# A state-space block on one core: sixteen elementwise products change engine, and the last group is ordered anew

### What is the reference?

```python
def _L0_attn_ref(x, W_in, conv_w, conv_b, W_x, W_dt, b_dt, A_log, D, W_out):
    xz = jnp.einsum('blh,ih->bli', x, W_in)
    x_proj, z = jnp.split(xz, 2, axis=-1)
    ...
    x_conv = jax.nn.silu(jnp.transpose(xc, (0, 2, 1)))      # xc: causal convolution of 4 taps
    x_ssm = jnp.einsum('bli,oi->blo', x_conv, W_x)
    ...
    dt = jax.nn.softplus(jnp.einsum('bli,oi->blo', dt_in, W_dt) + b_dt)
    alpha = jax.nn.sigmoid(dt * 0.1)
    B_gate = jax.nn.sigmoid(jnp.mean(Bm, axis=-1, keepdims=True))
    gated = (1.0 - alpha) * B_gate * x_conv
    alpha_c = jnp.clip(alpha, 0.01, 0.99)
    _, h = jax.lax.associative_scan(_linrec_combine, (alpha_c, gated), axis=1)
    C_gate = jax.nn.sigmoid(jnp.mean(Cm, axis=-1, keepdims=True))
    y = h * C_gate + D * x_conv
    y = y * jax.nn.silu(z)
    out = jnp.einsum('bli,hi->blh', y, W_out)
    return out
...
h = _L0_tok_ref(x, ...)                       # Haar wavelets of three levels, gated
h = h + _L0_attn_ref(_layernorm(h), ...)
h = h + _L0_ffn_ref(_layernorm(h), ...)       # quantised 256 -> 1024 -> 256, Gelu between
return h
```

### What does the change do?

GpSimd keeps sixteen of its 32 products, ordered by new waits so that they run beside VectorE's convolutions. The other sixteen are VectorE's: three `inputs` of two tiles each, and ten `outputs` of one tile. Silu of z has one buffer for even and one for odd groups. w2 has a buffer of its own, is loaded earlier, and its maximum is taken earlier. TensorE's last group comes ahead of all mixing, and the rows are mixed in another order with other banks. ScalarE does the decay of the last group's first two tiles between its softplus 1 and 2, with one more change of function table, and quantises w1 before the last group.

```diff
+        w2_raw = sb("w2_raw", HT * SIDE)[:, :]
+        silz_odd = sb("silz_odd", MT * GRP)
-        FIRST = (OB, X0, X0 + 1)
-        LAST = (GB, 2, 3, 4, 5, X0 + 1, OB, X0)
+        FIRST = (OB, X0, X0 + 1, GB)
+        LAST = DZ + FIRST
-        silz = tile(3)
+        silz = [tile(3), silz_odd[:, :]]
+        Y_POOL, Y_LATE = MT + 2, 2
...
-            gate_inputs(1)
-            gate_outputs(0, 0)
-            gate_outputs(0, 1)
-            gate_outputs(1, 0)
-            gate_inputs(2)
-            gate_outputs(1, 1)
-            gate_outputs(2, 0)
-            gate_inputs(3)
-            gate_outputs(2, 1)
-            gate_outputs(3, 0)
-            gate_outputs(3, 1)
+            after_recurrence(MT)
+            gate_inputs(1, 0, 3)
+            after_recurrence(MT + 1)
+            gate_inputs(1, 3, MT)
+            gate_outputs(0, 0, 2)
+            after_recurrence(MT + 2)
+            gate_outputs(0, 2, MT)
+            gate_outputs(1, 0, 1)
+            after_recurrence(MT + 3)
+            gate_inputs(2, 0, 2)
+            gate_outputs(1, 1, 2)
...
+            def last_group(g):
+                gate_rows(g)
+                for m in range(MT):
+                    time_step(g, m)
+                project(1, g, 0)
+                project(1, g, 1)
...
+                mix_first(0)
+                project(1, g, 2)
+                project(1, g, 3)
...
-            for r in range(3):
-                mix_first(r)
-            group(3)
-            pe.wait_ge(gate_ready, GROUPS)
-            turn_maxima(0, 2, GB)
-            for r in range(3, ROWS):
+            last_group(GROUPS - 1)
+            pe.wait_ge(gate_ready, GROUPS)
+            for r in range(1, 4):
                 mix_first(r)
...
+            for r in range(4):
+                pe.wait_ge(silz_ready, 2 * GROUPS - 1 + r // 2)
+                mix_last(r, (0, 1))
+            for r in range(4, ROWS):
+                mix_first(r)
+            for r in range(4):
+                mix_last(r, (2, 3))
+            for r in range(4, ROWS):
+                mix_last(r, range(MT))
...
+                if not nxt:
+                    nc.scalar.preload_act_table_set("silu_and_others")
+                    decay(g, 0, 2)
+                    nc.scalar.preload_act_table_set("softplus")
                 soft_plus(g, 2)
                 soft_plus(g, 3)
                 nc.scalar.preload_act_table_set("silu_and_others")
-                decay(g, 0, 2)
+                if nxt:
+                    decay(g, 0, 2)
...
+            act.wait_ge(w_scale_ready, 1)
+            quantise_weights(0, w1_raw, w1q)
+            group(3)
+            quantise_weights(1, w2_raw, w2q)
+            norm_back(2)
...
+            def inputs(g, m0, k):
+                dve.wait_ge(b_spread, 32 * (g + 1))
+                dve.wait_ge(xcv_ready, 2 * g + (m0 + k + 1) // 2)
...
+                V.tensor_tensor(rec[g % 2][:, c].rearrange("p (m n) -> p m n", m=k),
+                                xcv[g % 2][:, c].rearrange("p (m n) -> p m n", m=k),
+                                gates[:, 0:GRP].unsqueeze(1).broadcast_to([P, k, GRP]), MUL).then_inc(gated_late, k)
+
+            def outputs(g, a, b):
+                for m in range(a, b):
+                    dve.wait_ge(state_out, MT * g + m + 1)
+                    dve.wait_ge(silz_ready, 2 * g + m // 2 + 1)
+                    V.tensor_tensor(y_view(g, m), tokens_view(rec[g % 2], m), tokens_view(silz[g % 2], m), MUL)\
+                        .then_inc(y_late, 1)
...
             recur(1, 2, 1)
+            outputs(1, 2, 3)
             convolve(3, 2)
             convolve(3, 3)
             recur(1, 3, 1)
-            dve.wait_ge(w2_loaded, 16)
-            V.tensor_reduce(amax[:, 1:2], w2_raw, AX.X, MAX, apply_absolute_value=True)\
-                .then_inc(amax_ready, 1)
+            outputs(1, 3, MT)
+            scales(0, 2, OB, s_w, inv_w).then_inc(w_scale_ready, 1)
             recur(2, 0, 2)
-
+            inputs(2, 2, 2)
             recur(2, 2, 1)
+            outputs(2, 0, 2)
             recur(2, 3, 1)
-            add_mixed(2, FIRST * 3, range(3))
+            outputs(2, 2, MT)
+            inputs(3, 0, 2)
             recur(3, 0, 2)
-            row_maximum(0, 2, GB)
-            add_mixed(2, FIRST * 3, (3, 4))
+            inputs(3, 2, 2)
             recur(3, 2, 1)
+            outputs(3, 0, 2)
             recur(3, 3, 1)
-            scales(0, 2, GB, s_w, inv_w).then_inc(w_scale_ready, 1)
-            add_mixed(2, FIRST * 3, (5,))
-            add_mixed(2, FIRST * 3, (6, 7))
+            outputs(3, 2, MT)
+            add_mixed(2, FIRST * 2, range(4))
+            add_mixed(2, FIRST * 2, range(4, ROWS))
             norm(2)
```

More of the change, by code:

```diff
@@ L144, in build @@
         wdt_raw = dtb[1]
-        w2_raw = wave[:, 8192:10240]
         hid = arena[:, 0:HT * NTOK]
         hidq = wave[:, 0:HT * NTOK // 2].bitcast(bf16)
-        wbc = silz[0:STATE, 0:2 * INNER]
+        wbc = silz[0][0:STATE, 0:2 * INNER]
         y = [wave[:, i * MT * TOK:(i + 1) * MT * TOK] for i in range(SETS)]
@@ L206, in build @@
         gated = sem("gated")
+        gated_late = sem("gated_late")
         state_out = sem("state_out")
@@ L209, in build @@
         y_ready = sem("y_ready")
+        y_late = sem("y_late")
         mixed = sem("mixed")
@@ L232, in build, with y_view, tokens_view @@
         block = ctx.enter_context(nc.Block())
+        Y_POOL, Y_LATE = MT + 2, 2
+        def y_view(g, m):
+            v = y[g // GPS][:, m * TOK:(m + 1) * TOK].rearrange("p (r b g) -> p b g r", r=ROWS, b=IMG)
+            return v[:, 2 * (g % GPS):2 * (g % GPS) + 2]
+        def tokens_view(v, m):
+            return v[:, m * GRP:(m + 1) * GRP].rearrange("p (b g r) -> p b g r", b=2, r=ROWS)
         def load_detail(queue, l, src, b):
@@ L269, in _ @@
             sp.dma_start(b2s[:, :], b2_rep[:, :]).then_inc(b2_loaded, 16)
+            sp.dma_start(w2_raw.rearrange("p (k n) -> p k n", k=HT),
+                         w2_t.rearrange("(k p) n -> p k n", p=P)).then_inc(w2_loaded, 16)
             def spread_gates(g):
@@ L272, in spread_gates @@
                 if g >= 1:
-                    sp.wait_ge(gated, MT * g)
+                    sp.wait_ge(gated, min(MT * g, 2 * MT + 2))
+                if g == 3:
+                    sp.wait_ge(gated_late, 2)
                 for h in range(2):
@@ L281, in _ @@
             spread_gates(0)
-            sp.wait_ge(xn_front, 2)
-            sp.dma_start(w2_raw.rearrange("p (k n) -> p k n", k=HT),
-                         w2_t.rearrange("(k p) n -> p k n", p=P)).then_inc(w2_loaded, 16)
             for g in range(1, GROUPS):
@@ L333, in deviations, with gate_inputs @@
                     pool.wait_ge(rstd_ready, 2 * n + h + 1)
-            def gate_inputs(g):
+            def gate_inputs(g, a, b):
                 gate = gates[:, 0:GRP]
                 pool.wait_ge(b_spread, 32 * (g + 1))
-                for m in range(MT):
-                    if m % 2 == 0:
-                        pool.wait_ge(xcv_ready, 2 * g + m // 2 + 1)
+                for m in range(a, b):
+                    pool.wait_ge(xcv_ready, 2 * g + m // 2 + 1)
                     cm = slice(m * GRP, (m + 1) * GRP)
@@ L344, in gate_inputs, with gate_outputs, after_recurrence @@
                         .then_inc(gated, 1)
-            def gate_outputs(g, p):
-                for m in (2 * p, 2 * p + 1):
+            def gate_outputs(g, a, b):
+                for m in range(a, b):
                     pool.wait_ge(state_out, MT * g + m + 1)
[L350 to L357, removed]
+                    pool.wait_ge(silz_ready, 2 * g + m // 2 + 1)
+                    pool.tensor_tensor(out=y_view(g, m), in0=tokens_view(rec[g % 2], m),
+                                       in1=tokens_view(silz[g % 2], m), op=MUL).then_inc(y_ready, 1)
                     pool.wait_ge(y_ready, MT * g + m + 1)
+            def after_recurrence(n):
+                pool.wait_ge(state_out, n)
             deviations(0)
-            gate_inputs(0)
+            gate_inputs(0, 0, MT)
             merge()
             deviations(1)
-            gate_inputs(1)
-            gate_outputs(0, 0)
-            gate_outputs(0, 1)
-            gate_outputs(1, 0)
-            gate_inputs(2)
-            gate_outputs(1, 1)
-            gate_outputs(2, 0)
-            gate_inputs(3)
-            gate_outputs(2, 1)
-            gate_outputs(3, 0)
-            gate_outputs(3, 1)
+            after_recurrence(MT)
[9 more added lines that the diff above has]
+            gate_outputs(1, 1, 2)
             deviations(2)
@@ L474, in group @@
                 gate_rows(g)
+                if g == 2:
+                    turn_maxima(0, 2, OB)
                 if g == 0:
@@ L489, in group @@
                 time_step(g, 3)
+                if g == 2:
+                    spread_maximum(0, 2, OB)
                 if g == 0:
@@ L505, in group @@
                         project(1, g, m)
```

(88 more changed lines are left out.)

### Where does the old version spend its time?

How to read it: one execution, slowest core, us unless ns; L and a number is a source line. 1 busy time by engine, 2 the same in 40 slices (tenths; PEclk the granted TensorE clock), 3 DMA queues, 4 the chain that set the end, 5 groups by cost and what they waited for, 6 DMA issues and landing times.

```text
span 283.4 us, 2423 instructions
## 1 busy us (share of the span) xinstructions
PE 221.4 (78%) x740; PEld 118.4 (42%) x740; DVE 249.5 (88%) x487; ACT 136.4 (48%) x146; POOL 80.4 (28%) x65
## 2 busy tenths in 40 slices
PE   0000697989999999988999999998489749934984
PEld 0000344444444454433444564465378623312763
DVE  4999999999896999999999999349994986998994
ACT  0100014528472965954633924293075347985940
POOL 0000003000076349401281144704240300005992
PEclk9999999999999999999999999999959986995799
DMA  7999910000110140010100101100000000000123
GB/s 237 261 218 315 361 42 0 0 3 0 39 35 0 63 123 2 12 25 1 37 0 0 39 0 37 37 0 1 0 2 1 0 0 0 2 0 0 74 111 113
DMA packets 8348, 15.54 MB, mean 55 GB/s; under 512 B 1648, under 2 KB 3952, under 8 KB 8336
## 3 DMA queue, kind: packets, MB, share of 16 engines
q1 hardware_dynamic: 7408, 14.05, 16.6%
q10 hardware_dynamic: 928, 1.34, 2.3%
HBM read 11.20 MB, written 2.10 MB: 47 GB/s over the span
## 4 chain that ended last, share of the span: by engine, by line
DVE 47%; PE 38%; issue 8%; ACT 4%; DMA 1%; POOL 1%; DVEq 0%; POOLq 0%; ACTq 0%
PE ps L445 18%; PE ps L435 9%; PE ps L463 7%; DVE small L1181 6%; DVE arena L1005 4%; DVE arena L903 3%; DVE arena L1021 3%; DVE arena L1026 2%; DVE arena L1017 2%; DVE arena L1018 2%; DVE lh L903 2%; PE ps L616 2%; DVE arena L1029 2%; DVE small L964 2%; DVE wave L1204 2%
## 5 line engine op out<-in xcount | busy, mean ns | idle before, releaser
L435 PE MATMUL ps<-xnT,winT 128*128 128x512 f32 x128 | 57.8, 597 | 3.3 <-DVE arena L1005 3.3
L445 PE MATMUL ps<-arena,fold 128*128 128x512 f32 x128 | 56.1, 592 | 0.0
L355 POOL TENSOR_TENSOR wave<-arena 128x512 f32<-128x512 f32 x16 | 22.9, 1431 | 54.8 <-DVE arena L1029 35.5
L435 PEld LDWEIGHTS ps<-xnT,winT 128*128 128x128 f32 x128 | 23.8, 190 | 34.9 <-issue 26.5
L1005 DVE SCALAR_TENSOR_TENSOR arena<-ps,par,arena 128x510 f32<-128x510 f32 (+2 forms) x48 | 35.1, 744 | 2.4 <-ACT arena L673 1.2
L445 PEld LDWEIGHTS ps<-arena,fold 128*128 128x128 f32 x128 | 24.2, 190 | 30.1 <-issue 30.1
L343 POOL TENSOR_TENSOR arena<-arena,gates 128x512 f32<-128x512 f32 x16 | 23.4, 1496 | 47.2 <-DMA gates<-gate_row 31.7
L463 PE MATMUL ps<-woutT,wave 128*128 128x256 f32 x128 | 30.8, 402 | 5.3 <-DVE small L1057 5.3
L463 PEld LDWEIGHTS ps<-woutT,wave 128*128 128x128 f32 x128 | 25.7, 203 | 9.9 <-issue 6.2
L331 POOL TENSOR_TENSOR small<-small 128x4 f32<-128x4 f32 x8 | 9.0, 1125 | 59.9 <-DVE small L972 59.9
L410 PE MATMUL ps<-small,ones_blk 128*128 128x3 f32 (+2 forms) x10 | 2.4, 340 | 30.1 <-DVE lh L903 30.1
(11 more groups left out here) (113 smaller groups left out, 334.6 us busy)
## 6 DMA issues: line engine op xcount, KB each, us to landing
img<-in_x SPq DMA_DIRECT2D x4, 512.0 KB, 5.6
gates<-gate_row SPq DMA_DIRECT2D x16, 128.0 KB, 2.3
out<-img SPq DMA_DIRECT2D x7, 256.0 KB, 2.1
wave<-in_wd ACTq DMA_DIRECT2D x6, 192.0 KB, 11.7
wave<-in_wd SPq DMA_DIRECT2D x6, 192.0 KB, 12.5
arena<-in_w_x SPq DMA_DIRECT2D x1, 1024.0 KB, 18.7
arena<-in_w_dt_t SPq DMA_DIRECT2D x1, 1024.0 KB, 20.8
winT<-in_w_in_t SPq DMA_DIRECT2D x1, 1024.0 KB, 23.6
```

The lines of the kernel that those rows point to most:

```text
L355: pool.tensor_tensor(out=yo, in0=rec[g % 2][:, cm].rearrange("p (b g r) -> p b g r", b=2, r=ROWS), in1=silz[:, cm].rearrange("p (b g r) -> ...
L435: last = nc.tensor.matmul(bank(X0 + m % 2 if part == 0 else DZ[m]), lhsT=winT[:, c:c + P], rhs=xnT[:, k * NTOK + g * GRP:k * NTOK + (g + 1 ...
L445: last = nc.tensor.matmul(out, lhsT=w[:, k * stride + at:k * stride + at + P], rhs=xcv[g % 2][:, k * GRP:(k + 1) * GRP], start=k == 0, sto ...
```

### What were the times without the change?

| | before |
|---|---|
| median of 3 runs | 284.72 us |
| the profiled execution | 285.47 us, span 283.4 us |
| PE (matmul) busy | 221.4 us, 78% |
| DVE (VectorE) busy | 249.5 us, 88% |
| ACT (ScalarE) busy | 136.4 us, 48% |
| POOL (GpSimd) busy | 80.4 us, 28% |
| L343 POOL, x_conv by the B gate, 16 products | 23.4 us, 1496 ns each |
| L355 POOL, state by silu(z), 16 products | 22.9 us, 1431 ns each |

### What was expected?

TensorE was taken as the bound through groups 1 and 2, VectorE from 188 us on. Ending the second set's updates near 215 rather than 224.5 us gives 9 us, the rest unchanged: 275.5 us, range 272.5 to 280.

### Faster or slower?

The kernel now needs 1.5% less time.

The changed kernel took 281.12 us (median of four, 280.57 to 281.45) against 284.9 us for the kernel before (median of four, measured beside it on the same chip): a ratio of 0.9848 (0.9811 to 0.9884). It is faster by 3.8 us where 9.2 us were forecast, and its time lies above the forecast range of 272.5 to 280 us. The profiled execution took 280.57 us, with a span of 278.8 us.

The account below looks back on a forecast made before the run.

Parts of the forecast that it names:

- the new order lets the last group's recurrence begin near 178 us: Last group: 5.18 us of mixing goes behind it, 8.45 us of idle goes, VectorE gets there near 178 us.
- the early decay: Last group's first decay on ScalarE skips time steps 2 and 3; result near 176 us, not 188, for 1.3 us more.
- about 15 us of stretching against 11 us of products: VectorE, 97 to 180 us: stretching beside GpSimd against sixteen products taken over; perhaps 0.5 us gained up to 158 us.
- the price of a product by silu(z): VectorE's moved products: 1.23 us for two tiles, about 0.7 us for one.
- the first set's updates, "some 6.4 us", that "end near 203": All eight first-set updates stand behind the last recurrence, take some 6.4 us, end near 203 rather than 209.4 us.
- The wait for the second set's mixing: Before the second set's updates: the 2.9 us wait goes; these updates end near 215 rather than 224.5 us.
- The first set's normalisation and maxima: Behind the first set's updates: the normalisation and two maxima take 6 us.
- its 17 us and 4 us of products: VectorE's last recurrence takes about 17 us and its products 4 us, ending near 197 us, not 206.3.
- The way to the slower side: Strongest case against the forecast: three costs of about 11 us together, ending at 286 us; chance of slower 0.05.
- a lower granted clock through the mixing: Slower-side cost: the granted clock, which fell to 0.66 after a 5 us pause, falls for the whole mixing.
- the four rows which wait for VectorE make both engines wait in turn: Slower-side cost in the mixing: four rows now wait for VectorE, and both engines wait in turn; no separate size.
- moved products at twice their length: Slower-side cost: the products moved to VectorE run at twice their length; no separate size.

### Why was the prediction wrong: the gain was there, and its size was over-counted by two terms?

**Right: what brings the gain.** The forecast was that the new order lets the last group's recurrence begin near 178 us instead of 188. It began at 180.4 us, 7.6 us earlier. This is the main cause of the 3.8 us. With the new order and all products back on GpSimd the kernel kept the whole gain (ratio 0.9811 to the kernel before, where the full change has 0.9848, with overlapping intervals); with the products moved and the old order it was slower than before (1.0088). With only ScalarE's first decay of the last group put back behind the softplus of tiles 2 and 3, VectorE waited 4.17 us for it, and the ratio went to 0.9946. So by the medians the early decay carries about two thirds. The rest lies in what that kernel keeps, TensorE's last group ahead of the mixing above all; it was not taken apart, and the early w2 and w1 quantised ahead of the last group are in it too.

**Right: the products are no gain by themselves.** The forecast set about 15 us of stretching against 11 us of products and said that most of the difference ends in waits ahead of 158 us. So it was: VectorE waits 6.69 us more before group 2's convolution and 2.22 us before group 2's recurrence, which begins at 159.49 us where it began at 159.17. Behind it the exchange is even. 40.5 us pass from there to the first update with eleven product instructions on VectorE (1.2 us for two tiles, 1.0 for one), and 40.5 us with none there and GpSimd's products stretching its other instructions: a scan pair takes 3.30 us beside one and 1.27 alone, a clamp 1.39 and 0.43. SBUF is the memory that `arena`, `rec`, `gates` and the other buffers lie in. The Trainium skill's page "SBUF — State Buffer", section "Who interferes with whom", says that a VectorE instruction with two inputs in SBUF contends with GpSimd instructions that read SBUF, and one with a single such input outside the two-port modes does not. The trace agrees for the convolution, which takes one input from PSUM and one from SBUF: 4.52 us for six instructions whether GpSimd multiplies beside it or not. The clamp has a single input and is stretched all the same, so by that rule it would have to run in a two-port mode; no run here shows its mode.

**Wrong: the price of a product by silu(z).** The sum took 0.7 us, the duration of another product of equal size and type, which reads and writes in one run. These write values 512 bytes apart and take 1.02 to 1.07 us each; since one begins before the last has ended, eight of them behind 159 us took 7.1 us of VectorE's time where the sum has 5.6. That is 1.5 us too little. With their writes in one run each takes 0.69 us, and the recurrence and its products end 2.3 us earlier (197.7 instead of 200.0 us). The step that failed is that a duration was taken from an instruction with another access pattern.

**Wrong: the first set's updates, "some 6.4 us", that "end near 203".** They ended at 209.3 us, no earlier than before. The sum priced eight updates of VectorE (0.66 us per row) and put TensorE's mixing of rows 4 to 7, which the updates wait for, at nothing. Its price stood in the profile of before: a row is four products of f32, each two instructions, so the 24 instructions that took 5.18 us ahead of the last group are three rows of 1.73 us. Rows 4 to 7 need banks that VectorE empties only from 200.4 us on, with its first updates behind the recurrence. TensorE therefore stands still for 2.58 us and then gives a row every 1.73 us, and VectorE waits 2.3 us for rows 5 to 7. With these four rows in other banks, ahead of the second set, VectorE doesn't wait, the same updates took 6.6 us instead of 9.4, and the kernel's ratio fell to 0.9675, which is more than these 2.8 us explain. The 6.3 us won by the end of the recurrence are thus used up in two ways. In the kernel before, five of the eight updates were done before that end, three of them in the wait for the decay, and now all eight stand behind it; that took some 3.5 us (eight take 6.6 us without a wait, the last three took 3.1) and was forecast. The other 2.8 us are TensorE's rows, and were not.

**How the rest adds up.** The wait for the second set's mixing (2.90 us before) went as forecast: VectorE begins those updates at 213.76 us instead of 216.88, and they take 6.5 us instead of 7.6, since TensorE is ahead of them. That is why 4.3 us are left in the end. Two errors of the sum hid others, by luck. The first set's normalisation and maxima took 4.4 us (4.5 before) and not 6. And the start of the last recurrence near 178, its 17 us and 4 us of products make 199 and not the 197 us that the forecast wrote; measured were a start at 180.4, of which 0.8 is the first four products' price, 14.8 us of recurrence and 4.8 us of products, which end at 200.0. So of these 3.0 us, 1.5 are the products and 1.5 is what the other three leave. By the terms: 215 us forecast, and 1.5 (products), 1.5 (the rest up to the end of the recurrence), 3 (updates of the first set) and 0.5 (of the second) more, 1.6 less, make 219.9; measured 220.2. From there to the end the profiles of before and after need 58.9 and 58.6 us, as forecast.

**The way to the slower side came in part.** The forecast gave it three costs. The first, a lower granted clock through the mixing, did not come: the clock was 1.00 from 200.4 to 218 us, behind a pause of TensorE of 2.58 us. It was a real risk: with all products on GpSimd the pause was 3.20 us, the clock 0.50 from 202.5 to 204.5 us, and the same 80 mixing instructions took 19.22 us instead of 17.53. The second, that the four rows which wait for VectorE make both engines wait in turn, came, with TensorE's 2.58 us and VectorE's 2.3 us; the third, moved products at twice their length, came at half again (1.05 us for 0.7). The forecast named both, and its sum had neither.

### What carries over to other kernels?

When an order is changed, price the engine that feeds each new wait by the row or tile, and count instructions per tile from the source before dividing a group of the timeline by its count. A gap that an edit closes may have had a use: list what was done in it (here three updates, and two more ahead of the recurrence's end), and where it goes. A cost that is named as the way to the other side belongs in the sum if the new order makes it certain, as the wait of rows 4 to 7 was. Take a duration for a moved operation only from one with the same access pattern on all operands; and moving an operation from an engine that slows another one to that other engine may be an exchange of equals.

### What did the runs show of the hardware that I had not expected?

A product of 512 f32 values per partition on VectorE, with both inputs in SBUF, takes 0.69 us if all operands are runs, 1.05 us if it writes values 512 bytes apart, and 1.08 us if it reads both inputs 32 bytes apart and writes runs of 32. The Trainium skill has a rule for it: the page "SBUF — State Buffer", in the note on cachelines under "Door 1: The DMA port swizzle", says that each access that crosses to a new 16-byte line pays a penalty. The two distances here are both past 16 bytes, and both paid nearly the same, so the runs agree with it; none tried a distance under 16 bytes.

TensorE's clock behind the mixing. These are busy us of each engine and the granted clock (the figure behind POOL), of the changed kernel:

```profile
222.00:224.00 2.00, 1.75 (x12) 1.54 (x11) 2.00 (x4) 1.04 (x2) 0.00 (x0) 0.76 0.00 0
224.00:226.00 2.00, 1.63 (x8) 0.95 (x7) 1.25 (x3) 0.00 (x0) 0.00 (x0) 0.50 0.00 0
226.00:228.00 2.00, 0.39 (x2) 0.30 (x2) 1.44 (x6) 0.72 (x2) 0.00 (x0) 0.50 0.00 0
```

and of the one with products of one run, whose same stretch lies 2.3 to 3 us earlier:

```profile
220.00:222.00 2.00, 1.66 (x14) 1.22 (x12) 2.00 (x3) 0.76 (x2) 0.00 (x0) 1.00 0.00 0
222.00:224.00 2.00, 0.65 (x3) 0.37 (x3) 1.12 (x4) 0.00 (x0) 0.00 (x0) 1.00 0.00 0
```

The second set's last transposes and the small products behind them ran at the lower level (1.2 GHz) in one and at the upper (2.4 GHz) in the other, though the work ahead is the same in kind; eight of the transposes took 1.94 us in the one and 1.06 us in the other. The 1.4 us that this kernel gained beyond its edit's 2.3 us lie behind the second set's updates, where this is the difference that the profile shows; that it is all of the cause was not tested.
